# Attention in a transformer layer on one core: the softmax of the first head pair of each step is normalised on GpSimd, which then issues its row transfers in one burst

## The chip, the core and the metric

The kernel runs on one core of a Trainium2 chip. The metric is the device time of one execution in microseconds. Four compute engines work beside each other, each through its own list of instructions in order, bound together by semaphores: TensorE (matmuls, transposes; PE in the profile), VectorE (DVE), ScalarE (ACT) and GpSimd (POOL). SyncE (SP) only issues DMAs. GpSimd issues the indirect row transfers (gather and scatter by a list of row numbers).

## The reference

```python
x = x + 0.5 * ffn(layernorm(x), ...)         # 64 experts, 8 of them per row, plus a shared one
x = x + attention(layernorm(x), P_q, P_k, P_v, P_o)
x = x + 0.5 * ffn(layernorm(x), ...)

def attention(x, P_q, P_k, P_v, P_o):        # x (16, 256, 128), H 16 heads, K = V = 64
    Q = einsum('bmd,hdk->bhmk', x, P_q)
    Kt = einsum('bmd,hdk->bhmk', x, P_k)
    Vt = einsum('bmd,hdv->bhmv', x, P_v)
    logits = where(causal, einsum('bhmk,bhnk->bhmn', Q, Kt) / 8, -inf)
    o = einsum('bhmn,bhnv->bhmv', softmax(logits), Vt)
    return einsum('bhmv,hdv->bmd', o, P_o)
```

All is float32. Of the two expert layers, half of the rows of each (4 of 8 chunks of 512) go a sparse way: their rows are scattered to a table in memory sorted by expert, worked on there in tiles, gathered again (8 rows per row, one of each chosen expert) and added with their weights.

## The kernel before

Three stages follow each other: the first expert layer (`ffn_first`), `attention`, the second expert layer (`ffn_second`). In `attention` there are 64 steps: 16 sequences of 256 rows, by 4 steps of 4 heads, which are two head pairs. An engine's list is made by calling its `slot` for step after step (`run`), so the order on each engine is written out by hand. In slot k, beside step k, work for steps k-1 and k-2 stands:

- TensorE (`slot`): `project_qk` and `project_v` of step k (L1160 to L1162, L1178 to L1180), where `project_v` waits for `oT_done`; `output` of k-2 (L1248); `turn_prob` 0 of k-1 (L1216, waits for the normalised first pair); `score` of the first pair of k (L1195, L1199); `turn_prob` 1 and 2 of k-1 (they wait for the second pair); `score` of the second pair; now and then routing work in the bank of k; `weigh_values` of k-1 (L1231, the o product).
- ScalarE: `exps` of k-1, first then second pair (L1315, L1318), copies of q and k, of the turned prob (L1353), of v.
- VectorE: `copy_o` of k-2 (L1463), `normalise` of both pairs of k-1 (reciprocal L1449, four multiplications L1454 each), now and then a row norm, `maxima` of the first pair of k (L1471, L1472, L1475), routing of the second expert layer's rows (`routing`), `add`: half a tile of the first expert layer's gathered rows is added to x (L533), `maxima` of the second pair of k.
- GpSimd: `gather` of half a tile (four transfers, L516) in steps 0 to 31, `dispatch` of four transfers (L481) from step 49 on, and the row norms' powers (`front_rstd`, `rstd_of`). Behind each transfer `space` sets a small buffer to zero (L140), for nothing but room. GpSimd waits for VectorE's moments in front of a row norm, which comes behind steps 2 and 3 of four mostly, and for `added` in front of a gather whose buffer (three of them) is still in use. Nothing else holds it to the steps.

The gathers of the first layer's 16 tiles are 128 transfers of 128 rows. The dispatches scatter rows for the second layer: 15 of 32 halves here, the others in `ffn_second` behind it.

The lines behind the order of slot k on VectorE:

```python
if k >= 2 and (k - 2 < STEPS or not last):
    copy_o(c, k - 2)
if soft:
    normalise(c, k - 1, 0)
    normalise(c, k - 1, 1)
```

Of the kernel before, what the change touches and what calls it, by code (L numbers as in the profile page):

```python
# [15 lines left out]
P = 128  # L16
# [4 lines left out]
TOPK = 8  # L21
# [124 lines left out]
def router(ctx, nc, tag, order, w, x_all, b, x_rows, f):  # L146
# [317 lines left out]
    def on_gpsimd(pool):  # L464
# [10 lines left out]
        def dispatch(i):  # L475
# [4 lines left out]
            for j in HALVES[half]:  # L480
# [3 lines left out]
                b.space(pool)  # L484
# [20 lines left out]
def combiner(nc, x_all, b, y_rows, r, f, g_buf, gathered, added):  # L505
# [5 lines left out]
    def on_gpsimd(pool):  # L511
        def gather(t, js=range(TOPK)):
            if t >= GBUFS and js[0] == 0:
                pool.wait_ge(added, added_before + TOPK * (t - GBUFS + 1))
            for j in js:
# [3 lines left out]
                b.space(pool)  # L519
# [485 lines left out]
ADD_LAG = 3  # L1005


def attention(nc, w, x_all, banks, psum, rows, b, mix_rows, y_rows, first, second, gathered, added):
# [16 lines left out]
    with ExitStack() as ctx:  # L1025
# [19 lines left out]
        exp_done, inv_done, normed = sem("exp_done"), sem("inv_done"), sem("normed")  # L1045
# [38 lines left out]
        def row_tiles(b):  # L1084
            return slice(b * TB, (b + 1) * TB) if isinstance(b, int) else bass.ds(b * TB, TB)

# [8 lines left out]
        def _(pe):  # L1095
# [106 lines left out]
            def turn_prob(c, k, g, live):  # L1202
                s, _ = at(c, k)
                pe.wait_ge(normed, 2 * s + (1 if g == 0 else 2))
# [185 lines left out]
        def _(dve):  # L1390
# [54 lines left out]
            def normalise(c, k, pair):  # L1445
                s, _ = at(c, k)
                i = k % 2
                dve.wait_ge(exp_done, 2 * s + pair + 1)
                nc.vector.reciprocal(inv[:, i, pair, :, :], mass[:, i, pair, :, :]).then_inc(inv_done, 1)  # L1449
                dve.wait_ge(inv_done, 2 * s + pair + 1)  # L1450
                for h in range(2):
                    o = (2 * pair + h) * NPB
                    for late, (a, b) in enumerate(((o, o + P), (o + P, o + NPB))):
                        m = nc.vector.tensor_scalar(prob[:, a:b], prob[:, a:b],  # L1454
                                                    inv[:, i, pair, late, h:h + 1], None, ALU.mult)
                m.then_inc(normed, 1)
# [27 lines left out]
            def slot(c, k, last):  # L1484
# [5 lines left out]
                if soft:  # L1490
                    normalise(c, k - 1, 0)
                    normalise(c, k - 1, 1)
# [9 lines left out]
                t, half = divmod(k - ADD_LAG, 2)  # L1502
                if 0 <= t < SPARSE * CT:
                    add(t, HALVES[half], chunk_of)
                if live:
                    maxima(c, k, 1)
                if k % QUADS == 1 and b_now + 1 < NB:
                    xT_low(b_now + 1, (k // QUADS + 1) % 2)
# [9 lines left out]
        def _(pool):  # L1518
# [14 lines left out]
            for k in range(STEPS):  # L1533
                if k < 2 * SPARSE * CT:
                    gather(k // 2, HALVES[k % 2])
                if k >= A_DISPATCH:
                    dispatch(k - A_DISPATCH)
                if front_row(k, 6) is not None:
                    front_rstd(front_row(k, 6))
                if moments_row(k) is not None:  # L1540
                    rstd_of(moments_row(k))

# [606 lines left out]
```

## Time and profile before

| | us |
|---|---|
| median of 3 runs | 1772.33 (1764.0 to 1773.72) |
| the profiled execution | 1774.22 |
| its span, from first to last instruction | 1772.5 |
| TensorE busy | 1603.1 |
| VectorE busy | 1210.6 |
| ScalarE busy | 782.4 |
| GpSimd busy | 733.1 |
| attention, within the span | about 565 to 1254 |

The profile is of one execution, taken by the hardware profiler. A line of a group of instructions names the source line, engine, operation, what is written and read, shapes and count, then busy time and the mean of one in ns, then the engine's idle time just before them and what ended it. A timeline row has start and length in us first. A row of the windows has start and end, the length, the busy us of TensorE, its weight loads, VectorE, ScalarE and GpSimd (instructions in brackets), TensorE's granted clock as a share of 2.4 GHz, the DMA share and GB/s. A row of the waits has who waited for whom: us in total, times, the longest. TensorE's ends are modelled. a_oT is the copy of o, a_top the maxima, a_prob the exponentials, a_inv the reciprocals of their sums, a_g the gathered rows, banks the accumulation memory (PSUM) of TensorE.

### The profile page before, as it was taken

To read this page: it belongs to the slowest core of one execution; us is meant where nothing else is said; L and a number is where in the kernel's file an instruction comes from. 1 tells how busy PE (TensorE), PEld (TensorE's weight loads), DVE (VectorE), ACT (ScalarE), POOL (GpSimd) and SP (SyncE) were. 2 spreads that over 40 slices of the span, in tenths; PEclk is the share of its full clock that TensorE was granted. 3 is DMA by queue.
4 is the path that set the end of the run, shared out by engine and by line. 5 is a ranking of instruction groups with operands and counts; after the bars stand their busy time and mean duration, and the time that the engine had idled before them with its cause. 6 is when DMAs were issued, how large, how long until landed. Compare 5 with 4: busy or idle time off the path is not lost. (4 is left out here: it accounts for less than half of the span.)

```text
span 1772.5 us, 27442 instructions
## 1 busy us (share of the span) xinstructions
PE 1603.1 (90%) x8683; PEld 1031.1 (58%) x8683; DVE 1210.6 (68%) x3446; ACT 782.4 (44%) x2105; POOL 733.1 (41%) x1119
## 2 busy tenths in 40 slices
PE   5899999998998898788888998779798999999999
PEld 2344444446887666666666776557345988444443
DVE  4687888663554677877777778655486775668665
ACT  2333232223444666655556776556323544223222
POOL 1000388882001655554420003472686000888850
PEclk9999999998999999999999999999999999999999
DMA  9998455543664110000000000010355676565652
GB/s 189 202 249 219 115 146 146 137 117 95 189 191 120 32 30 25 25 25 22 22 13 1 1 1 19 25 40 13 99 144 135 172 192 166 132 158 130 157 135 60
DMA packets 202044, 181.32 MB, mean 102 GB/s; under 512 B 39408, under 2 KB 154288, under 8 KB 201904
## 3 DMA queue, kind: packets, MB, share of 16 engines
q1 hardware_dynamic: 175056, 132.34, 31.1%
q0 software_dynamic: 16384, 33.59, 6.8%
q10 hardware_dynamic: 10464, 13.63, 2.3%
q8 instruction: 75, 1.23, 0.3%
q14 instruction: 65, 0.53, 0.1%
HBM read 121.83 MB, written 57.67 MB: 101 GB/s over the span
## 5 line engine op out<-in xcount | busy, mean ns | idle before, releaser
L838 ACT ACTIVATE f_hid<-banks 128x512 f32<-128x512 f32 (+1 forms) x264 | 157.6, 597 | 507.2 <-PE banks L798 463.4
L481 POOL DMA_INDIRECT x_rows<-r_xk,r_idx x256 | 266.2, 1040 | 129.2 <-POOLq L1025 47.4
L860 DVE TENSOR_TENSOR f_hid<-banks,f_hid 128x512 f32<-128x512 f32 (+1 forms) x264 | 181.7, 688 | 148.5 <-ACT f_hid L838 132.1
L810 PE MATMUL banks<-f_hid,wd 128*128 128x512 f32 x528 | 272.7, 600 | 10.9 <-DVE f_hid L873 10.9
L794 PE MATMUL banks<-r_xT_d,gu 128*128 128x512 f32 x528 | 275.3, 603 | 4.9 <-DMA wd<-in_L_ffn_We_down 3.2
L798 PE MATMUL banks<-r_xT_d,gu 128*128 128x512 f32 x528 | 273.1, 599 | 0.0
L873 DVE TENSOR_TENSOR f_hid<-f_mix_wide,f_hid 128x512 f32<-128x512 f32 x256 | 175.9, 687 | 31.3 <-DMA f_mix_wide<-mix_rows 29.0
L516 POOL DMA_INDIRECT f_g<-y_rows,r_idx x128 | 130.2, 1018 | 161.8 <-DMA y_rows<-f2q_yq 132.4
L810 PEld LDWEIGHTS banks<-f_hid,wd 128*128 128x128 f32 x528 | 99.8, 192 | 145.0 <-issue 124.1
L516 POOL DMA_INDIRECT a_g<-y_rows,r_idx x128 | 124.5, 973 | 126.8 <-POOLq L1598 105.6
L798 PEld LDWEIGHTS banks<-r_xT_d,gu 128*128 128x128 f32 x528 | 100.6, 191 | 129.5 <-issue 126.8
L140 POOL MEMSET r_spare<- 128x256 f32 x512 | 169.0, 330 | 0.5
L1353 ACT COPY a_probT<-banks 128x512 f32<-128x512 f32 x192 | 107.1, 588 | 138.9 <-PE banks L1216 130.1
L794 PEld LDWEIGHTS banks<-r_xT_d,gu 128*128 128x128 f32 x528 | 96.8, 191 | 119.3 <-issue 111.1
L1471 DVE TENSOR_REDUCE a_top<-banks 128x2 f32<-128x256 f32 x128 | 54.0, 422 | 130.3 <-PE banks L1199 95.6
L1454 DVE TENSOR_SCALAR a_prob<-a_prob,a_inv 128x128 f32<-128x128 f32 (+1 forms) x512 | 138.3, 344 | 4.5
L1195 PE MATMUL banks<-a_kT,a_qT 64*128 64x128 f32 (+1 forms) x1024 | 124.0, 362 | 4.3 <-issue 4.3
L1315 ACT ACTIVATE a_prob<-banks,a_bias 128x128 f32<-128x128 f32 x256 | 98.4, 384 | 63.3 <-DVE a_bias L1475 58.1
L1318 ACT ACTIVATE a_prob<-banks,a_bias 128x256 f32<-128x256 f32 x256 | 126.2, 493 | 0.0
L1216 PE MATMUL banks<-ident,a_prob 128*128 128x128 f32 x768 | 111.4, 281 | 12.4 <-issue 7.3
L1231 PE MATMUL banks<-a_probT,a_v 128*64 128x256 f32 (+1 forms) x1024 | 97.3, 332 | 12.2 <-ACT a_v L1336 9.0
L1216 PEld LDWEIGHTS banks<-ident,a_prob 128*128 128x128 f32 x768 | 93.1, 146 | 25.0 <-issue 15.0
(237 smaller groups left out, 2864.3 us busy)
## 6 DMA issues: line engine op xcount, KB each, us to landing
f_mix_wide<-mix_rows SPq DMA_DIRECT2D x124, 512.0 KB
x_rows<-zero ACTq DMA_DIRECT2D x12, 1024.0 KB, 6.6
f1q_xq<-x_rows SPq DMA_DIRECT2D x48, 256.0 KB, 3.0
y_rows<-f1q_yq SPq DMA_DIRECT2D x48, 256.0 KB, 2.4
f2q_xq<-x_rows SPq DMA_DIRECT2D x48, 256.0 KB, 3.1
y_rows<-f2q_yq SPq DMA_DIRECT2D x48, 256.0 KB, 2.4
x_rows<-r_xk,r_idx POOLq DMA_INDIRECT x256
wd<-in_L_ffn_We_down SPq DMA_DIRECT2D x7, 512.0 KB, 10.6
```

Source lines behind the costliest of these rows:

```text
L140: nc.gpsimd.memset(b.spare[:, :], 0.0).then_inc(spare_cleared, 1)
L481: nc.gpsimd.indirect_dma_start(x_rows[:, :], bass.IndirectOffsetOnAxis(ap=b.idx[:, f, CT * k + t, j:j + 1], axis=0), b.xk[:, k, t, :], Non ...
L516: nc.gpsimd.indirect_dma_start(g_buf[:, t % GBUFS, j, :], None, y_rows[:, :], bass.IndirectOffsetOnAxis(ap=b.idx[:, f, t, j:j + 1], axis=0 ...
L794: nc.tensor.matmul(gate_bank[g % 3][0:rows, :], w["gu"][:, 0, experts, :].rearrange("p e f -> p (e f)"), x, start=True, stop=True)
L798: nc.tensor.matmul(up_bank[g % 3][0:rows, :], w["gu"][:, 1, experts, :].rearrange("p e f -> p (e f)"), x, start=True, stop=True).then_inc( ...
L810: mm = nc.tensor.matmul(acc[:, :], w["wd"][0:rows, 2 * p, :], d.hid[0:rows, g % HIDS, :], start=(p == 0), stop=(p == PAIRS))
L838: nc.scalar.activation(d.hid[0:rows, g % HIDS, :], gate_bank[g % 3][0:rows, :], ACT.Silu)\
L860: nc.vector.tensor_tensor(d.hid[0:rows, g % HIDS, :], up_bank[g % 3][0:rows, :], d.hid[0:rows, g % HIDS, :], ALU.mult).then_inc(gated, 1)
L873: nc.vector.tensor_tensor(d.hid[:, g % HIDS, :], d.mix_wide[:, n % 2, p % SPREAD, :], d.hid[:, g % HIDS, :], ALU.mult).then_inc(weighted, 1)
L1216: mm = nc.tensor.transpose(bank[:, j * P:(j + 1) * P], prob[:, n * P:(n + 1) * P], w["ident"][:, :])
L1318: e = nc.scalar.activation(prob[:, o + P:o + NPB], scores[pair][h][:, P:NPB], ACT.Exp, bias=bias[:, i, pair, 1, h:h + 1], scale=HD ** -0.5 ...
L1454: m = nc.vector.tensor_scalar(prob[:, a:b], prob[:, a:b], inv[:, i, pair, late, h:h + 1], None, ALU.mult)
```

## The change

GpSimd takes the four multiplications that normalise the first pair of each step, in place. VectorE keeps that pair's reciprocal, now behind the second maxima of the same slot (before, it stood one slot later behind `copy_o`), and the whole second pair. `normed` becomes two semaphores. GpSimd's list of a step begins with the normalising of the step before and its row norm, then come three transfers of the gather (four of the dispatch) without the memsets between them. The gather takes 3 transfers a step in place of 4, over 43 steps, and VectorE adds 3 a step in place of 4, in steps 4 to 46 in place of 3 to 34. Outside of attention nothing changes.

```diff
-        def dispatch(i):
+        def dispatch(i, spaced=True):
...
-                b.space(pool)
+                if spaced:
+                    b.space(pool)
...
-        def gather(t, js=range(TOPK)):
+        def gather(t, js=range(TOPK), spaced=True):
...
-ADD_LAG = 3
+GATHER_STEP, ADD_LAG = 3, 4
...
+        def prob_parts(k, pair):
+            for h in range(2):
+                o = (2 * pair + h) * NPB
+                for late, (start, end) in enumerate(((o, o + P), (o + P, o + NPB))):
+                    yield prob[:, start:end], inv[:, k % 2, pair, late, h:h + 1]
+
+        def lists_of(k):
+            return range(max(GATHER_STEP * k, 0), min(max(GATHER_STEP * (k + 1), 0), SPARSE * CT * TOPK))
...
-                pe.wait_ge(normed, 2 * s + (1 if g == 0 else 2))
+                pe.wait_ge(normed_early if g == 0 else normed_late, s + 1)
...
-            def normalise(c, k, pair):
+            def invert(c, k, pair):
                 s, _ = at(c, k)
-                i = k % 2
                 dve.wait_ge(exp_done, 2 * s + pair + 1)
-                nc.vector.reciprocal(inv[:, i, pair, :, :], mass[:, i, pair, :, :]).then_inc(inv_done, 1)
-                dve.wait_ge(inv_done, 2 * s + pair + 1)
-                for h in range(2):
-                    o = (2 * pair + h) * NPB
-                    for late, (a, b) in enumerate(((o, o + P), (o + P, o + NPB))):
-                        m = nc.vector.tensor_scalar(prob[:, a:b], prob[:, a:b],
-                                                    inv[:, i, pair, late, h:h + 1], None, ALU.mult)
-                m.then_inc(normed, 1)
+                nc.vector.reciprocal(inv[:, k % 2, pair, :, :], mass[:, k % 2, pair, :, :]).then_inc(inv_done, 1)
+
+            def normalise_late(c, k):
+                s, _ = at(c, k)
+                invert(c, k, 1)
+                dve.wait_ge(inv_done, 2 * s + 2)
+                for part, scale in prob_parts(k, 1):
+                    m = nc.vector.tensor_scalar(part, part, scale, None, ALU.mult)
+                m.then_inc(normed_late, 1)
...
                 if soft:
-                    normalise(c, k - 1, 0)
-                    normalise(c, k - 1, 1)
+                    normalise_late(c, k - 1)
...
-                t, half = divmod(k - ADD_LAG, 2)
-                if 0 <= t < SPARSE * CT:
-                    add(t, HALVES[half], chunk_of)
+                for i in lists_of(k - ADD_LAG):
+                    add(i // TOPK, (i % TOPK,), chunk_of)
                 if live:
                     maxima(c, k, 1)
+                    invert(c, k, 0)
...
-            for k in range(STEPS):
-                if k < 2 * SPARSE * CT:
-                    gather(k // 2, HALVES[k % 2])
-                if k >= A_DISPATCH:
-                    dispatch(k - A_DISPATCH)
+            def normalise_early(k):
+                pool.wait_ge(inv_done, 2 * k + 1)
+                for part, scale in prob_parts(k, 0):
+                    m = nc.gpsimd.tensor_scalar(part, part, scale, None, ALU.mult)
+                m.then_inc(normed_early, 1)
+
+            def row_rstd(k):
                 if front_row(k, 6) is not None:
                     front_rstd(front_row(k, 6))
                 if moments_row(k) is not None:
                     rstd_of(moments_row(k))
+
+            for k in range(STEPS):
+                if k >= 1:
+                    normalise_early(k - 1)
+                    row_rstd(k - 1)
+                for i in lists_of(k):
+                    gather(i // TOPK, (i % TOPK,), spaced=False)
+                if k >= A_DISPATCH:
+                    dispatch(k - A_DISPATCH, spaced=False)
+            normalise_early(STEPS - 1)
+            row_rstd(STEPS - 1)
```

The list of GpSimd before, behind the row norm of step 7; a_g are transfers of the gather, and the pair of transfer and memset goes on like this for twelve transfers:

```order
L988 TENSOR_TENSOR n_veps<-n_moments,eps 128x2 [waits n_ln_step]
L991 TENSOR_TENSOR n_rstd<-n_veps,minus_half 128x2 [waits n_rstd_step]
L516 DMA a_g<-y_rows,r_idx 128x128 [waits added]
L140 MEMSET r_spare 128x256 [waits spare_cleared]
L516 DMA a_g<-y_rows,r_idx 128x128
```

The same place with the change, from the normalising of step 7 to that of step 8:

```order
L1547 TENSOR_SCALAR a_prob<-a_prob,a_inv 128x128 [waits a_inv_done]
L1547 TENSOR_SCALAR a_prob<-a_prob,a_inv 128x256
L1547 TENSOR_SCALAR a_prob<-a_prob,a_inv 128x128
L1547 TENSOR_SCALAR a_prob<-a_prob,a_inv 128x256
L990 TENSOR_TENSOR n_veps<-n_moments,eps 128x2 [waits n_ln_step]
L993 TENSOR_TENSOR n_rstd<-n_veps,minus_half 128x2 [waits n_rstd_step]
L517 DMA a_g<-y_rows,r_idx 128x128 [waits added]
L517 DMA a_g<-y_rows,r_idx 128x128 x2
L1547 TENSOR_SCALAR a_prob<-a_prob,a_inv 128x128 [waits a_inv_done]
```

The memsets are gone, three transfers stand together, and on either side of them is a wait for a reciprocal of VectorE.

The list of VectorE before, where one slot without routing or row norm meets the next, from the additions to the second pair's first multiplication:

```order
L533 SCALAR_TENSOR_TENSOR x_all<-a_g,r_w,x_all 128x128 [waits added] x4
L1471 TENSOR_REDUCE a_top<-banks 128x2 [waits a_scores_done]
L1472 TENSOR_REDUCE a_top<-banks 128x2
L1475 TENSOR_SCALAR a_bias<-a_top 128x4 [waits a_top_step]
L1463 COPY a_oT<-banks 128x512 [waits a_o_done,a_out_done]
L1449 RECIPROCAL a_inv<-a_mass 128x4 [waits a_exp_done]
L1454 TENSOR_SCALAR a_prob<-a_prob,a_inv 128x128 [waits a_inv_done]
L1454 TENSOR_SCALAR a_prob<-a_prob,a_inv 128x256
L1454 TENSOR_SCALAR a_prob<-a_prob,a_inv 128x128
L1454 TENSOR_SCALAR a_prob<-a_prob,a_inv 128x256
L1449 RECIPROCAL a_inv<-a_mass 128x4 [waits a_exp_done]
L1454 TENSOR_SCALAR a_prob<-a_prob,a_inv 128x128 [waits a_inv_done]
```

And with the change, from the second and third of three additions to the second pair's last multiplication:

```order
L535 SCALAR_TENSOR_TENSOR x_all<-a_g,r_w,x_all 128x128 [waits added] x2
L1483 TENSOR_REDUCE a_top<-banks 128x2 [waits a_scores_done]
L1484 TENSOR_REDUCE a_top<-banks 128x2
L1487 TENSOR_SCALAR a_bias<-a_top 128x4 [waits a_top_step]
L1460 RECIPROCAL a_inv<-a_mass 128x4 [waits a_exp_done]
L1475 COPY a_oT<-banks 128x512 [waits a_o_done,a_out_done]
L1460 RECIPROCAL a_inv<-a_mass 128x4 [waits a_exp_done]
L1467 TENSOR_SCALAR a_prob<-a_prob,a_inv 128x128 [waits a_inv_done]
L1467 TENSOR_SCALAR a_prob<-a_prob,a_inv 128x256
L1467 TENSOR_SCALAR a_prob<-a_prob,a_inv 128x128
L1467 TENSOR_SCALAR a_prob<-a_prob,a_inv 128x256
```

The first pair's reciprocal has moved ahead of the copy of o, its multiplications are gone, and of the two rounds of reciprocal and multiplications behind the copy one is left.

## Rows read from the trace of the kernel before

**Rows 1.** The page, busy time of each engine over the span.
```profile
PE 1603.1 (90%) x8683; PEld 1031.1 (58%) x8683; DVE 1210.6 (68%) x3446; ACT 782.4 (44%) x2105; POOL 733.1 (41%) x1119
```

**Rows 2.** Windows: steps 0-3, 4-31, 32-35, 36-39, 40-43, 44-47, 48-51, 52-55, 56-59.
```profile
565.30:604.40 39.10, 33.75 (x254) 26.03 (x255) 22.34 (x75) 25.07 (x82) 21.80 (x34) 0.91 0.10 29
604.40:919.80 315.40, 262.15 (x2030) 199.23 (x2028) 233.72 (x804) 190.16 (x644) 158.93 (x253) 0.95 0.09 24
919.80:961.00 41.20, 34.14 (x282) 26.24 (x283) 33.71 (x126) 26.66 (x93) 1.76 (x4) 1.00 0.01 2
961.00:997.00 36.00, 34.78 (x292) 27.12 (x292) 27.32 (x100) 26.95 (x93) 1.79 (x4) 1.00 0.01 1
997.00:1035.40 38.40, 36.20 (x303) 28.25 (x302) 30.89 (x117) 28.49 (x100) 1.79 (x5) 1.00 0.00 1
1035.40:1072.00 36.60, 34.46 (x291) 26.75 (x289) 27.72 (x100) 25.49 (x88) 1.30 (x4) 1.00 0.01 2
1072.00:1115.70 43.70, 37.28 (x292) 28.18 (x292) 36.25 (x138) 26.61 (x92) 16.55 (x27) 0.96 0.06 19
1115.70:1158.80 43.10, 35.20 (x277) 26.40 (x278) 24.84 (x83) 26.01 (x88) 21.70 (x34) 0.96 0.08 26
1158.80:1210.10 51.30, 36.30 (x284) 27.16 (x282) 24.56 (x72) 27.17 (x91) 42.50 (x66) 0.97 0.14 44
```

**Rows 3.** Waits of TensorE, then of VectorE, 565 to 1254 us.
```profile
PE banks L1178 <- DVE a_oT L1463: 68.1, 39, 4.4
...
DVE a_top L1471 <- PE banks L1199: 95.6, 65, 5.3
DVE a_top L1471 <- remote: 33.8, 12, 3.8
DVE a_oT L1463 <- remote: 17.9, 10, 2.7
```

**Rows 4.** Timeline: Pool's burst begins; scores end and maxima start, twice.
```profile
1160.03 1.08 POOL L481 DMA_INDIRECT x_rows<-r_xk,r_idx  x1 [0.20 <-issue]
...
1164.95 0.39 PE L1199 MATMUL banks<-mask,ident_b 128*128 128x256 bf16 x2
...
1165.38 0.42 DVE L1471 TENSOR_REDUCE a_top<-banks 128x2 f32<-128x256 f32 x1 [0.83 <-issue]
...
1176.70 0.39 PE L1199 MATMUL banks<-mask,ident_b 128*128 128x256 bf16 x2
...
1180.78 0.42 DVE L1471 TENSOR_REDUCE a_top<-banks 128x2 f32<-128x256 f32 x1 [1.78 <-remote]
```

**Rows 5.** Timeline of TensorE, and a window behind that wait.
```profile
755.32 0.55 PE L1178 MATMUL banks<-pv_hi,n_xT_hi 128*128 128x256 f32 x1 [4.41 <-DVE a_oT L1463]
...
755.30:760.40 5.10, 5.08 (x20) 4.26 (x22) 2.10 (x9) 2.26 (x7) 0.00 (x0) 0.50 0.00 0
```

**Rows 6.** Lines of VectorE by form: 961 to 1072; 1160 to 1206; 604.4 to 919.8.
```profile
L1454 DVE TENSOR_SCALAR a_prob<-a_prob,a_inv 128x256 f32<-128x256 f32 x48 | 16.7, 348 | 0.0
L1454 DVE TENSOR_SCALAR a_prob<-a_prob,a_inv 128x128 f32<-128x128 f32 x48 | 13.6, 284 | 0.8
L1449 DVE RECIPROCAL a_inv<-a_mass 128x4 f32<-128x4 f32 x24 | 4.1, 171 | 0.8 <-ACT a_prob L1318 0.6
...
L1454 DVE TENSOR_SCALAR a_prob<-a_prob,a_inv 128x256 f32<-128x256 f32 x16 | 7.5, 468 | 0.0
...
L533 DVE SCALAR_TENSOR_TENSOR x_all<-a_g,r_w,x_all 128x128 f32<-128x128 f32 x112 | 39.0, 348 | 3.0
```

**Rows 7.** Lines of Pool by form: 604.4 to 919.8, then 0 to 20.
```profile
L516 POOL DMA_INDIRECT a_g<-y_rows,r_idx x112 | 109.0, 973 | 18.8 <-issue 18.7
...
L1817 POOL TENSOR_SCALAR_AFFINE_SELECT mask<-mask 128x256 bf16<-128x256 bf16 x1 | 0.4, 412 | 0.0
L1793 POOL TENSOR_SCALAR_AFFINE_SELECT ident<-ident 128x128 f32<-128x128 f32 x1 | 0.3, 287 | 0.2 <-POOL ident L1791 0.2
```

**Rows 8.** Timeline: maxima and exponentials end, turn of prob; copy of o, turn of prob.
```profile
1226.87 0.17 DVE L1475 TENSOR_SCALAR a_bias<-a_top 128x4 f32<-128x4 f32 x1
...
1226.91 0.25 ACT L1318 ACTIVATION_READ_ACCUMULATOR a_prob<-banks,a_bias 128x1 f32 x1
...
1230.18 0.60 PE L1216 MATMUL banks<-ident,a_prob 128*128 128x128 f32 x4
...
1184.50 0.69 DVE L1463 COPY a_oT<-banks 128x512 f32<-128x512 f32 x1 [2.16 <-remote]
...
1186.98 0.60 PE L1216 MATMUL banks<-ident,a_prob 128*128 128x128 f32 x4
```

More of the change, by code:

```diff
@@ L518, in gather @@
                     bass.IndirectOffsetOnAxis(ap=b.idx[:, f, t, j:j + 1], axis=0)).then_inc(gathered[t % GBUFS], 16)
-                b.space(pool)
+                if spaced:
+                    b.space(pool)
         return gather
@@ L1044, in attention @@
         scores_done, top_step, bias_done = sem("scores_done"), sem("top_step"), sem("bias_done")
-        exp_done, inv_done, normed = sem("exp_done"), sem("inv_done"), sem("normed")
+        exp_done, inv_done = sem("exp_done"), sem("inv_done")
+        normed_early, normed_late = sem("normed_early"), sem("normed_late")
         prob_turned, probT_done = sem("prob_turned"), sem("probT_done")
```

## The prediction, made before the changed kernel was run

> **What bounds the kernel now.** I read the page first, then the attention stretch in groups of four steps, then its waits, then single steps as timelines.
>
> TensorE is busy 90% of the span and VectorE 68% [rows 1]. The change lies in the attention stretch alone, 565 to 1254 us, so I cut that stretch where Pool starts the row norm behind every fourth step and read how long four steps take [rows 2]. The work of four steps is nearly the same everywhere, and the time is not. Steps 36 to 39 take 36.0 us with TensorE busy 34.78: they are TensorE's own work. Steps 40 to 43, with more routing on VectorE, take 38.4; steps 32 to 35, with that routing and 12 additions, 41.2. In none of these three does Pool issue transfers. The seven groups from step 4 to 31, where it does, take 315.4, or 45.1 each; steps 56 to 59, which have neither routing nor additions but 42.50 us of Pool work, take 51.3.
>
> The waits say how this is lost. TensorE's largest wait is for the copy of o on VectorE, 68.1 us in 39 waits [rows 3]. That copy stands on VectorE behind routing, additions and the second maxima of the step. On VectorE one row stands out: 33.8 us in 12 waits of the maxima are ended by something the profile can't name ("remote").
>
> Single steps name it. Pool starts a burst at 1160.03 [rows 4]. Inside its first four transfers VectorE takes up the maxima 0.04 us after TensorE's last score matmul (1164.95 + 0.39 to 1165.38). Beside the twelfth, TensorE's scores are done at 1177.09, and VectorE starts their maxima at 1180.78, beside the fifteenth and 3.7 us later, having been idle for 1.78 of them. I compared the idle waits of VectorE and ScalarE on TensorE like these over the whole stretch: of 58 up to the fifth transfer of a burst none is over 0.1 us, of 82 from the sixth on 61 are over 1 us, of 116 beyond the bursts one is. **So long unbroken bursts of transfers make TensorE's signals reach the others late.** The bursts are long because Pool isn't bound to the steps: it stops only for a row norm, so it issues 4 transfers, then 12 in a row, and 32 in steps 56 to 59.
>
> Where lateness and routing meet, TensorE idles 4.41 us (755.32) and then runs at a granted clock of 0.50, the 1.2 GHz level, for about 5 us [rows 5], so such a stall costs nearly twice.
>
> **The change, part by part.**
>
> *Bursts.* Before, the gathers of several steps run through, with a memset behind each transfer; now each step's three transfers have a wait for `inv_done` on either side (the rows of order above). No burst can be longer than 3 in the gathers and 4 in the dispatches. Unspaced, a transfer costs 0.97 us [rows 7] and 0.17 of issue gap (18.8 us over 112), so 3.4 us for three and 4.6 for four, inside the some 7 us in which the old bursts did no harm (five transfers with their memsets). I price steps without late signals by groups that have no transfers. 12 additions cost 41.2 - 38.4 = 2.8 us in a group [rows 2], 0.23 each, less than the 0.35 that one takes [rows 6], as part of them fits where VectorE waits for the second scores.
>  - Steps 4 to 31: two groups with full routing at 41.2 and five with less at 36.0 + 2.8 = 38.8 make 276.4 against 315.4: -39.0.
>  - Steps 0 to 3: 39.1 against 36.0: -3.1.
>  - Steps 52 to 55 and 56 to 59: 43.1 and 51.3 against 36.0 each: -7.1 and -15.3. VectorE has little or nothing of routing there.
>  - Steps 48 to 51 are heavy with placing on VectorE (36.25 busy of 43.7): 0.
>
> *Additions.* 128 before and after, but 3 a step over steps 4 to 46 in place of 4 over 3 to 34. Steps 32 to 35 keep 12. Steps 36 to 39 and 40 to 43 get 12 each, 44 to 46 get 8: 32 x 0.23 = +7.5. The last transfer of a tile is issued at least one step ahead of the tile's first addition, so I let no addition wait for data.
>
> *Normalising on Pool.* VectorE loses two multiplications of 348 and two of 284 ns a step [rows 6], 1.26 us. I cost this at no gain: they stand between the copy of o and the first maxima, and VectorE is idle before those maxima in nearly every step (95.6 + 33.8 us in 77 waits [rows 3]). What covers them is TensorE's path from the copy of o to the first scores. On Pool, nothing of this form is in the trace. From below I take VectorE's own 1.3 us; the nearest rows, which read, compute and write, are the select of 128x128 at 287 ns and the one of 128x256, in bf16, at 412 [rows 7], 2 x (287 + 412) = 1.4 us; from above four times what a transfer takes it, 3.9. I take 1.4, as the selects are the same kind of pass over the same columns. It starts about 0.2 us after the second maxima and TensorE needs it for the first turn of prob: at 1230.18 where the maxima ended at 1227.04 [rows 8], so there are 2.9 us; where TensorE has waited for the copy of o, about 2.5 (0.69 for the copy that ends at 1185.19, then 1.8 to the turn at 1186.98 [rows 8]). So it costs nothing, and a price up to 2.5 would not either. Pool's own step is then 1.4 + 3.4, in some steps with a row norm of about 1 us, in the last ones 1.4 + 4.6: under the 9.0 us of a step in the quickest group, so Pool is ready for the next `inv_done`. If it weren't, every following turn of prob would be late.
>
> *The reciprocal.* The one of the first pair (171 ns [rows 6], some 0.2 with its gap) moves ahead of the copy of o, where 39 waits of TensorE end: 39 x 0.2 = +7.8. Its own wait, for the exponentials of the first pair, is next to nil: even in the light step of [rows 8] they end at 1227.16, 0.12 behind VectorE's maxima.
>
> *The second pair* starts when its exponentials are there, as before. VectorE's 128x256 multiplication takes 348 ns where Pool rests and 468 beside bursts [rows 6]; the second pair may pay 0.2 us a step for Pool beside it, hidden behind the score matmuls ahead of the second turn.
>
> Sum: -39.0 - 3.1 - 7.1 - 15.3 + 7.5 + 7.8 = -49.2 us. Against the profiled execution, 1774.2 us, that is 1725; the median of the runs was 1.9 lower, so I forecast **1723 us**. The stage behind attention starts earlier by the same amount and has the same 68 row transfers left to issue, so nothing is given back there.
>
> **Rivals.**
> *A. The signals stay late.* If what counts is how densely transfers are issued, a transfer each 1.13 us in place of 1.46 could bring lateness within three or four. For it: only spaced bursts are in the trace. Against: the stops for row norms, shorter than a step, were enough for the next burst to begin harmlessly, and now every burst has a stop behind it. Half of the 61.4 us kept lost gives 1754, all of it 1785.
>
> *B. Pool's normalising is late (slower than before).* Each us above 2.5 goes into all 64 steps through the turn of prob; from 2.5 + 49/64 = 3.3 us on the change loses. At 3.9 us: 1.4 x 64 = +90 in place of nothing, +41 in all, so 1813. For it: no such operation is in the trace, and VectorE's multiplications slow beside Pool's bursts. Against: the selects.
> The Trainium skill speaks against this change: Perfetto Trace Analysis, Optimizing Scalar/DVE Operations, says that work moved between VectorE and GpSimd may not help, as they share a port; SBUF — State Buffer, SBUF: two separate sides, makes this an exclusive lock per instruction. The 348 against 468 ns agree in direction. By these and the twofold price of GPSIMD Engine Reference, Engine selection, an estimate for Pool is 2 x 1.26 + 1.26 behind VectorE's second pair = 3.8 us, and the sum would be -49 + 1.3 x 64 = +34, 1806.
>
> *C. VectorE's relief counts after all.* If the 1.26 us were on the path at each of the 39 waits, another 49 us would go: 1674. For it: VectorE is busy 33.71 of 41.2 us in steps 32 to 35. Against: the idle time ahead of the first maxima.
>
> **The numbers.** Mine 0.74, A 0.15 (two thirds of it still faster), B 0.07, C 0.04. My case alone reaches from 1700 (additions absorbed, slow-clock stretches gone in full, reciprocal hidden) to 1745 (additions at their full 0.35, the first four steps unchanged, dispatches of four late by a transfer). The range 1700 to 1757 takes in A's half and leaves out B, C and A's rest. A measurement of this kernel can tell about 0.5% from no change, here 9 us: faster 0.86, same 0.06, slower 0.08.
>
> **What would show it.** Right: idle waits of VectorE named "remote" gone; steps 56 to 59 near 36 us; steps 4 to 31 near 39.5 a group; steps 36 to 47 some 8 to 10 us longer in all; the clock at 1.00 nearly throughout; four Pool multiplications in 1.1 to 2 us, and no wait of TensorE for a_prob of the first pair. Wrong: TensorE waiting at the turn of prob for Pool (B), maxima starting over 1 us behind their scores (A), or TensorE's wait for the copy of o below 20 us (C).

## The result, and the profile with the change

The change took **1751.14 us** (median of 10 runs, 1746.93 to 1755.28) against 1773.28 us of the kernel before (10 runs, 1764.0 to 1780.21): a ratio of 0.9873, with a 95% interval of 0.9853 to 0.9894. The forecast was 1723 us, within 1700 to 1757. The sign is right, but the gain is 22 us where I forecast 49 to 50. The profiled execution took 1748.14 us, with a span of 1746.4 against 1772.5.

The page's busy times:

```profile
PE 1598.5 (92%) x8683; PEld 1018.4 (58%) x8683; DVE 1160.5 (66%) x3190; ACT 778.2 (45%) x2105; POOL 871.8 (50%) x1187
```

Against [rows 1] VectorE is busy 50 us less and Pool 139 us more. The next fence has windows of the changed kernel: steps 0 to 3, 4 to 31, 32 to 35, 36 to 39, 40 to 43, 44 to 47, 48 to 51, 52 to 55 and 56 to 59, with columns as in [rows 2].

```profile
566.00:603.70 37.70, 33.40 (x252) 25.00 (x251) 18.99 (x59) 25.51 (x88) 22.37 (x28) 0.90 0.08 22
603.70:891.50 287.80, 254.23 (x2028) 190.09 (x2028) 199.94 (x664) 187.94 (x645) 183.04 (x226) 0.99 0.07 20
891.50:935.50 44.00, 37.41 (x293) 28.08 (x292) 31.34 (x109) 27.00 (x93) 25.92 (x33) 0.96 0.07 19
935.50:976.60 41.10, 35.95 (x292) 26.86 (x291) 28.77 (x95) 26.92 (x93) 26.04 (x33) 1.00 0.07 20
976.60:1020.60 44.00, 37.18 (x290) 27.72 (x288) 31.11 (x109) 26.99 (x94) 21.03 (x27) 0.96 0.05 13
1020.60:1063.00 42.40, 36.13 (x293) 27.33 (x294) 28.61 (x95) 27.02 (x94) 14.21 (x21) 1.00 0.00 1
1063.00:1107.10 44.10, 36.31 (x294) 27.04 (x293) 32.41 (x121) 26.34 (x92) 25.47 (x31) 1.00 0.06 19
1107.10:1145.10 38.00, 34.99 (x287) 26.16 (x285) 21.95 (x66) 26.59 (x93) 28.66 (x34) 1.00 0.11 32
1145.10:1182.50 37.40, 35.12 (x286) 26.33 (x287) 20.97 (x56) 26.17 (x92) 28.91 (x35) 1.00 0.09 29
```

Steps 56 to 59 fell from 51.3 [rows 2] to 37.4 us, near the 36 forecast. Steps 4 to 31 fell by 27.6 and not by 39, and steps 36 to 47 grew from 111.0 to 127.5, by 16.5 where 8 to 10 were forecast. Something costs time in every step, whether it has additions or not. The waits from 565 to 1240 us name it (who waited for whom: us in total, times, the longest):

```profile
DVE a_top L1483 <- PE banks L1211: 123.5, 69, 6.0
...
PE banks L1190 <- DVE a_oT L1475: 53.2, 41, 2.9
...
PEld banks L1228 <- POOL a_prob L1547: 46.0, 57, 3.5
...
PE banks L1228 <- POOL a_prob L1547: 21.9, 35, 3.3
```

The maxima's waits named "remote" [rows 3] are gone, and of the copy of o's 17.9 us of them 1.3 is left. The profile gives that name only to a signal that came about 1.5 us or more behind the end of what sent it (the least late of the kernel before is 1.55); smaller delays stand under TensorE's own name. Counted from TensorE's modelled ends, 86 of 260 maxima and copies in attention for which VectorE or ScalarE sat idle began over 0.15 us late before, by up to 5.4. With the change it is 12 of 209, by up to 1.6, none of them beside the gathers. TensorE's wait for the copy of o is 53.2 us, where it was 68.1. New is the turn of prob (L1228) that waits for Pool's multiplications, 35 times on TensorE and 57 times on its weight loads. Pool's lines by form, over the same stretch, have the reason:

```profile
L1547 POOL TENSOR_SCALAR a_prob<-a_prob,a_inv 128x256 f32<-128x256 f32 x128 | 124.0, 969 | 0.0
L1547 POOL TENSOR_SCALAR a_prob<-a_prob,a_inv 128x128 f32<-128x128 f32 x128 | 77.0, 601 | 197.0 <-DVE a_inv L1460 194.4 <-issue 2.6
```

The four multiplications of a step take 2 x (601 + 969) = **3.14 us**. I took 1.4, and said that up to 2.5 nothing would be lost. The timeline of one of the last, light steps shows one round:

```profile
1208.01 0.18 DVE L1460 RECIPROCAL a_inv<-a_mass 128x4 f32<-128x4 f32 x1 [0.37 <-issue]
...
1208.29 3.17 POOL L1547 TENSOR_SCALAR a_prob<-a_prob,a_inv 128x128 f32<-128x128 f32 x4 [0.87 <-DVE a_inv L1460]
1208.38 0.69 DVE L1475 COPY a_oT<-banks 128x512 f32<-128x512 f32 x1 [0.19 <-PE banks L1243]
...
1209.84 1.38 DVE L1467 TENSOR_SCALAR a_prob<-a_prob,a_inv 128x128 f32<-128x128 f32 x4
...
1211.52 0.66 PE L1228 MATMUL banks<-ident,a_prob 128*128 128x128 f32 x4 [0.45 <-POOL a_prob L1547]
```

Pool starts 0.1 us behind the reciprocal and ends at 1211.46; TensorE, done with everything else, takes up the turn 0.06 us later, having idled for 0.45. VectorE, whose work on the second pair starts 1.5 us after Pool's and lies beside it, takes 1.38 us for its own four.

### The profile page after: what moved, and what is told of

The parts are those of the page before. It is cut to its first block and busy times, and to the rows that moved or that the text cites. A ratio compares the mean times of both kernels' runs of the same rounds, so it can differ in the third digit from the quotient of the medians.

```text
span 1746.4 us, 27254 instructions
## 1 busy us (share of the span) xinstructions
PE 1598.5 (92%) x8683; PEld 1018.4 (58%) x8683; DVE 1160.5 (66%) x3190; ACT 778.2 (45%) x2105; POOL 871.8 (50%) x1187
## 5 line engine op out<-in xcount | busy, mean ns | idle before, releaser
L1547 POOL TENSOR_SCALAR a_prob<-a_prob,a_inv 128x128 f32<-128x128 f32 (+1 forms) x256 | 198.3, 785 | 197.0 <-DVE a_inv L1460 194.4
L796 PEld LDWEIGHTS banks<-r_xT_d,gu 128*128 128x128 f32 x528 | 96.9, 191 | 118.7 <-issue 110.7
L1228 PE MATMUL banks<-ident,a_prob 128*128 128x128 f32 x768 | 110.4, 281 | 24.2 <-POOL a_prob L1547 21.9
L1228 PEld LDWEIGHTS banks<-ident,a_prob 128*128 128x128 f32 x768 | 87.2, 143 | 48.9 <-POOL a_prob L1547 46.0
L140 POOL MEMSET r_spare<- 128x256 f32 x324 | 106.7, 329 | 0.2
```

Source lines behind the costliest of these rows:

```text
L140: nc.gpsimd.memset(b.spare[:, :], 0.0).then_inc(spare_cleared, 1)
L796: nc.tensor.matmul(gate_bank[g % 3][0:rows, :], w["gu"][:, 0, experts, :].rearrange("p e f -> p (e f)"), x, start=True, stop=True)
L1228: mm = nc.tensor.transpose(bank[:, j * P:(j + 1) * P], prob[:, n * P:(n + 1) * P], w["ident"][:, :])
L1547: m = nc.gpsimd.tensor_scalar(part, part, scale, None, ALU.mult)
```

## The experiments

**What was to be told apart.** Theory 1: Pool's 3.14 us are longer than their cover of 2.5 to 2.9 us (the time from Pool's start, behind the reciprocal, until TensorE needs the first pair), and the rest goes into all 64 steps. Rivals: the reciprocal that moved ahead of the copy of o costs it (theory 2 of the expectations); or the additions, spread over more steps, do (theory 3); or the late signals were worth less than forecast; or what VectorE and Pool share costs it, whichever multiplications Pool does. (In the expectations of kernels that are about bursts, theory 1 is the prediction's step on bursts.) Each kernel is compared with the kernel before on its own chip; there were three chips besides the first, and the kernel before took 1796.9, 1797.2 and 1770.4 us on them.

### All multiplications back on VectorE

`normalise_first` has the first pair's reciprocal and its four multiplications, on VectorE, in their old place.

```diff
                 if soft:
+                    normalise_first(c, k - 1)
                     normalise_late(c, k - 1)
...
                     maxima(c, k, 1)
-                    invert(c, k, 0)
...
                 pool.wait_ge(inv_done, 2 * k + 1)
-                for part, scale in prob_parts(k, 0):
-                    m = nc.gpsimd.tensor_scalar(part, part, scale, None, ALU.mult)
-                m.then_inc(normed_early, 1)
```

> The changed kernel with the first pair normalised on VectorE again, at its old place behind the copy of o and with its reciprocal there; GpSimd still waits for that reciprocal in front of its three unspaced transfers. Theory 1 (the price on Pool, 3.1 us for the four multiplications against the 1.4 I took, is what is missing) and theory 2 (the first pair's reciprocal and its wait stand ahead of the copy of o) both say about 1720 to 1730. Theory 3 (the additions spread over more steps cost what is missing) says 1745 or more. TensorE's waits for a_prob of Pool are gone, no late signals.

Measured: 1727.57 us (1722.44 to 1728.13), 0.9631 of the kernel before [0.9597, 0.9666]. With the short bursts and the three additions of the change, but nothing normalised on Pool, it is 24 us faster than the change (1751.14 on the first chip; 21 against the 1748.71 measured below on a third). Steps 36 to 47 take 118.7 us, 7.8 more than before, which is what the additions were forecast to cost there. So the additions aren't what is missing. Theories 1 and 2 said the same here and are told apart by the next two kernels.

This kernel also shows late signals in bursts of three:

```profile
642.66 0.39 PE L1211 MATMUL banks<-mask,ident_b 128*128 128x256 bf16 x2
...
643.78 0.42 DVE L1491 TENSOR_REDUCE a_top<-banks 128x2 f32<-128x256 f32 x1 [1.53 <-PE banks L1211]
```

The scores are done at 643.05 us, beside the last of three transfers, and VectorE, idle for 1.53 us, takes them up 0.73 us later. Counted like this, 70 of 185 such waits are over 0.15 us late, 35 of them beside the gathers by up to 1.1 us, the others beside the dispatches of four by up to 2.1. The expectation "no late signals" didn't hold.

### Half of Pool's multiplications left out

```diff
-                for part, scale in prob_parts(k, 0):
+                for part, scale in list(prob_parts(k, 0))[:2]:
                     m = nc.gpsimd.tensor_scalar(part, part, scale, None, ALU.mult)
```

> The changed kernel, but Pool multiplies only the first head of the first pair; the second head stays unnormalised (that part of the computation is left out). Theory 1: Pool's work of 1.6 us is inside the cover of 2.5 to 2.9 us, TensorE's 21.9 us of waits for it go and more with them, 1720 to 1730. Theory 2 and 3: within 5 us of the changed kernel, 1746 to 1753.

The second head of each first pair stays unnormalised here. Measured: 1721.88 us (1719.85 to 1728.3), 0.9605 [0.9564, 0.9646], and TensorE has no wait for Pool. This is what theory 1 said, and far from the 1746 to 1753 of theories 2 and 3. The reciprocal stands ahead of the copy of o here, as in the change. TensorE's wait for that copy here, then in the kernel above, with the reciprocal behind the copy:

```profile
PE banks L1190 <- DVE a_oT L1475: 52.9, 42, 2.9
...
PE banks L1190 <- DVE a_oT L1483: 44.7, 35, 2.8
```

The early reciprocal goes with 8 us more of this wait. Over steps 4 to 47 this kernel takes 437.0 us and the one above 434.2. So its place costs something, some 3 us in these 44 steps, though far too little to be what is missing. The two kernels differ in VectorE's multiplications too, so this price isn't exact.

### The reciprocal back behind the copy of o

```diff
                 if soft:
+                    invert(c, k - 1, 0)
                     normalise_late(c, k - 1)
...
                     maxima(c, k, 1)
-                    invert(c, k, 0)
```

> The changed kernel with the first pair's reciprocal behind the copy of o again, Pool still normalising. Theory 1: Pool starts 0.7 to 0.9 us later in a step, and TensorE waits that much longer for the first turn of prob in most steps: slower than the changed kernel by 30 to 55 us. Theory 2: faster than it by 8 us or more.

Measured: 1815.13 us (1812.4 to 1820.57), 1.0129 [1.0089, 1.0168], 1.3% slower than the kernel before. Pool starts later, so more of its 3.14 us is uncovered. TensorE's waits, 565 to 1300 us:

```profile
PE banks L1228 <- POOL a_prob L1547: 84.1, 60, 3.3
PE banks L1190 <- DVE a_oT L1475: 50.3, 37, 2.8
```

60 waits at the turn of prob in place of 35, and hardly less at the copy of o. The early place of the reciprocal is worth some 64 us (1815.1 less the change's 1751.1 on another chip), more than the 30 to 55 I expected, and without it the change would be slower than the kernel before.

### The bursts alone

The kernel before, with Pool held in each step at the first pair's reciprocal of the step before; four transfers a step with their memsets, additions and normalising as they were:

```diff
             for k in range(STEPS):
+                if k >= 1:
+                    pool.wait_ge(inv_done, 2 * k - 1)
                 if k < 2 * SPARSE * CT:
```

> The kernel before with one thing added: Pool waits for the first pair's reciprocal of the step before in front of each step's four spaced transfers. If long unbroken bursts make TensorE's signals late, this alone gives most of the 61 us that I put on bursts: 1715 to 1735, steps 56 to 59 near 36 us, no wait of VectorE ended by something unnamed. If the pace or number of transfers made them late, it stays above 1760.

Measured: **1719.26 us** (1718.14 to 1722.31), 0.9582 [0.9548, 0.9616]. One wait a step, nothing moved, gives more than the whole change. VectorE's waits of this kernel, 565 to 1240 us, have no "remote" left (by TensorE's ends 35 of 202 idle waits are still over 0.15 us late, by up to 1.45):

```profile
DVE a_top L1471 <- PE banks L1199: 87.5, 73, 3.0
DVE a_oT L1463 <- PE banks L1231: 13.3, 17, 3.1
```

### The kernel before and the change once more, on another chip

> The kernel before once more, to have its trace beside the experiments on their chip, where it took 1797 us and not 1773. Theory 1 (late signals of TensorE in long bursts are what bursts cost): the groups of steps with long bursts (steps 4 to 31, 56 to 59) carry the extra time, so 'remote' waits of VectorE are above the 51.7 us of the profile read for the prediction, and steps 36 to 47 take the same 111 us. Rival (the whole program runs slower on this chip): steps 36 to 47 and the expert layers are longer by 1.3% as well.

> The changed kernel once more, on the chip of the experiments. If the chip alone adds to bursts of the kernel before, the change takes about 1751 us here as well, and its ratio to the kernel before is about 0.974 to 0.987. If the chip adds to everything, 1775 and 0.987.

Measured: 1800.99 us for the one traced execution of the kernel before, whose median of seven on this chip is 1797.19, and 1748.71 (1746.22 to 1755.66) for the change, 0.9743 [0.9697, 0.9789]. VectorE's waits of the kernel before on this chip, 565 to 1280 us:

```profile
DVE a_top L1471 <- remote: 58.4, 14, 6.0
DVE a_oT L1463 <- remote: 27.5, 13, 4.4
```

They were 33.8 and 17.9 us [rows 3]. Steps 36 to 47, without transfers, take 110.9 us on either chip, to 0.1 us, and what follows attention 523.5 and 520.5. So the late signals cost some 24 us more here, and the change, which has hardly any of them, takes the same time on both to 0.2% (by the traces its attention takes 660.1 and 665.3 us). Its gain is 1.3% on one chip and 2.6% on another, and the kernel before makes the difference.

### Two and three multiplications on Pool, the others on VectorE

```diff
-                pe.wait_ge(normed_early if g == 0 else normed_late, s + 1)
+                if g == 0:
+                    pe.wait_ge(normed_early, s + 1)
+                    pe.wait_ge(normed_mid, s + 1)
+                else:
+                    pe.wait_ge(normed_late, s + 1)
...
                 if soft:
+                    dve.wait_ge(inv_done, 2 * (k - 1) + 1)
+                    for part, scale in list(prob_parts(k - 1, 0))[2:]:
+                        m = nc.vector.tensor_scalar(part, part, scale, None, ALU.mult)
+                    m.then_inc(normed_mid, 1)
                     normalise_late(c, k - 1)
...
-                for part, scale in prob_parts(k, 0):
+                for part, scale in list(prob_parts(k, 0))[:2]:
                     m = nc.gpsimd.tensor_scalar(part, part, scale, None, ALU.mult)
```

> The change, but Pool normalises the first head of the first pair only (two multiplications, 1.57 us by the changed kernel's trace), and VectorE the second head, behind the copy of o. Nothing is left out. Theory 1 (Pool's 3.14 us are late by some 0.4 to 0.6 us a step): with 1.57 us on Pool and 0.63 to 0.7 on VectorE both halves lie inside the cover of 2.5 to 2.9 us, so no wait of TensorE for Pool, and 1722 to 1730 us, level with all of it on VectorE (1727.6). Rival (any multiplication on Pool slows VectorE through what they share, and that decides): 1740 or more.

The other kernel has `[:3]` and `[3:]`:

> The change, but Pool does three of the first pair's four multiplications (0.60 + 0.97 + 0.60 = 2.17 us by the changed kernel's trace) and VectorE the fourth. Nothing is left out. Theory 1 (a cover of 2.5 to 2.9 us, and all above it goes into each step): level with two on Pool, 1720 to 1728. Rival (each multiplication on Pool costs its share of the 25 us that four of them cost over two): about 1736.

Measured: two on Pool 1723.85 us (1721.48 to 1724.38), 0.9597 [0.9558, 0.9636]; three on Pool 1719.24 us (1715.55 to 1720.35), 0.9708 [0.9676, 0.9741] of a kernel before that takes 1770.4 on that chip. Two against four is on one chip: 1723.85 against 1748.71. The rival of what VectorE and Pool share said 1740 or more for two on Pool, and falls. The third multiplication costs nothing, the fourth some 25 to 32 us: a step in the curve, as the theory has it, and no slope. Pool's lines with three, 565 to 1240 us:

```profile
L1556 POOL TENSOR_SCALAR a_prob<-a_prob,a_inv 128x128 f32<-128x128 f32 x128 | 78.8, 616 | 223.3 <-DVE a_inv L1465 222.9 <-issue 0.3
L1556 POOL TENSOR_SCALAR a_prob<-a_prob,a_inv 128x256 f32<-128x256 f32 x64 | 62.4, 974 | 0.0
```

That is 2 x 0.62 + 0.97 = 2.21 us a step. TensorE's waits in the same kernel:

```profile
PE banks L1191 <- DVE a_oT L1480: 52.1, 40, 2.9
...
PE banks L1233 <- POOL a_prob L1556: 2.4, 1, 2.4
```

One wait for Pool is left of 35. Attention takes 627.5 us here (first copy of q to the end of the output's last matmuls) and 660.1 with the change: 32.6 us in 64 steps, 0.51 a step. With 3.14 us of work this puts the cover at some 2.6 us, inside the 2.5 to 2.9 of the prediction.

### How long, and how dense, a burst may be

The kernel before without the memsets behind attention's transfers, Pool not held to the steps:

```diff
-                    gather(k // 2, HALVES[k % 2])
+                    gather(k // 2, HALVES[k % 2], spaced=False)
...
-                    dispatch(k - A_DISPATCH)
+                    dispatch(k - A_DISPATCH, spaced=False)
```

> The kernel before without the memsets behind the row transfers of attention; Pool isn't bound to the steps, so up to 12 and 32 transfers follow each other without room. Theory 1 (the number of transfers in an unbroken burst decides): as long bursts as before, so signals stay late and it takes within 15 us of the kernel before. Rival 1 (how dense the transfers are decides): slower than before by 15 us or more. Rival 2 (the memsets' own writes cause the lateness): the late signals go, and it takes 1735 or less.

Measured: 1874.37 us (1873.49 to 1877.39), 1.0439 [1.0396, 1.0482], 77 us slower. My theory that the number in a burst alone decides fell: density counts too. The memsets don't cause the lateness either, as it grew without them. The timeline has TensorE, Pool and VectorE around one copy of o in the last long burst:

```profile
1245.44 1.52 PE L1233 MATMUL banks<-a_probT,a_v 128*64 128x256 f32 x16 [1.56 <-ACT a_v L1338]
...
1251.30 0.95 POOL L481 DMA_INDIRECT x_rows<-r_xk,r_idx  x1 [0.30 <-issue]
...
1279.57 0.69 DVE L1465 COPY a_oT<-banks 128x512 f32<-128x512 f32 x1 [27.59 <-remote]
...
1280.40 0.55 PE L1180 MATMUL banks<-pv_hi,n_xT_hi 128*128 128x256 f32 x1 [31.43 <-DVE a_oT L1465]
```

The product that this copy takes up was done at 1245.44 + 1.52 = 1246.96 us. VectorE takes it up at 1279.57, 32.6 us later, and 27 us after the end of the last transfer of this burst in Pool's trace; TensorE idles 31.43 us for that copy.

Then two steps of Pool for one gate, so eight transfers with their memsets (the first edit), and a gate in each step without memsets (the second):

```diff
             for k in range(STEPS):
+                if k >= 2 and k % 2 == 0:
+                    pool.wait_ge(inv_done, 2 * k - 1)
```

```diff
+                if k >= 1:
+                    pool.wait_ge(inv_done, 2 * k - 1)
                 if k < 2 * SPARSE * CT:
-                    gather(k // 2, HALVES[k % 2])
+                    gather(k // 2, HALVES[k % 2], spaced=False)
```

> The kernel before with Pool held at the first pair's reciprocal in every second step, so bursts are 8 transfers with their memsets. Theory 1 (signals go late from about the sixth transfer of a burst): between the gate in each step (1719) and the kernel before (1773 to 1797), at about 1735 to 1760, with some 'remote' waits of VectorE. Rival (any gate lets the queue drain, so eight do no harm): 1725 or less.

> The kernel before with Pool held in every step, and the memsets behind the transfers left away: bursts of four without room. Theory 1 (four are too few for late signals however dense they are): within 8 us of the spaced ones, 1712 to 1728. Rival A (density brings lateness into four, as it made long bursts dearer by 77 us): 1735 or more.

Measured: bursts of eight 1747.78 us (1738.57 to 1755.45), 0.985 [0.9808, 0.9892]; bursts of four without room 1735.51 us (1729.7 to 1738.42), 0.9804 [0.977, 0.9837]. With eight, signals are late again; the copy of o, for one, in VectorE's waits from 565 to 1240 us:

```profile
DVE a_oT L1463 <- remote: 22.5, 13, 3.0
```

With four unspaced, the idle waits named "remote" add up to 3.4 us in attention, where the gate with spaced transfers has none. The time is just what the rival said, 1735 or more, 16 us above the gate with spaced transfers. But of these 16 only 4.1 lie in attention by the two traces (641.3 against 637.2 us), the profiled spans are 7.3 apart, and the chips differ. By TensorE's ends 68 of 207 idle waits are over 0.15 us late without memsets, 35 of 202 with them, so density makes more signals late at four as well. By how much it costs time isn't settled.

### Two on Pool, with the old transfers and additions

```diff
-GATHER_STEP, ADD_LAG = 3, 4
+GATHER_STEP, ADD_LAG = 4, 3
...
-                    gather(i // TOPK, (i % TOPK,), spaced=False)
+                    gather(i // TOPK, (i % TOPK,))
...
-                    dispatch(k - A_DISPATCH, spaced=False)
+                    dispatch(k - A_DISPATCH)
```

> Two of the four multiplications on Pool, two on VectorE, with four transfers a step with their memsets and the additions as in the kernel before (four a step, lag 3). Pool's step is then 1.57 + 5.8 + up to 1 = 8.4 us under a step of 9.0, hardly any room. Theory 1: Pool stays in time, and VectorE's relief of two multiplications doesn't count, so about 1719 to 1726, no better than the gate alone (1719). Rival (VectorE's relief counts where it is busiest): 1714 or less. Third: Pool comes late to the next step's multiplications after row norms, 1730 or more.

Measured: 1719.15 us (1717.05 to 1721.29), 0.9703 [0.9669, 0.9737], level with three on Pool on the same chip (1719.24), and with the gate alone on another. Pool isn't late. By the whole time two multiplications fewer on VectorE show no gain. By the traces attention takes 628.3 us here and 637.2 with the gate alone, while it begins at 568.7 and 563.9 us of the span, on two chips. Only 1 of 176 idle waits is over 0.15 us late here, against 35 of 202 with the gate alone, so what attention gains can't be put down to VectorE's relief.

## Why the prediction was wrong in size

**The step that failed** is the price of the four multiplications on Pool: "I take 1.4, as the selects are the same kind of pass over the same columns." They took 3.14 us. I had bounded them by 1.3 and 3.9, and named 3.3 as the point from which the change loses; the truth lay nearer the upper end, and I took the value near the lower, from an operation of another kind. The range held the time all the same, but by its margin for other cases: what happened isn't the case that I called likeliest. It was rival B's mechanism at a price short of break-even: by its own working (3.14 - 2.5) x 64 = 41 us, against 32.6 measured, since the cover is nearer to 2.6 than to 2.5. The estimate by the Trainium skill in rival B, 3.8 us and 1806, had the better price for the multiplications and the wrong sign of the change. Two things in it didn't hold. The twofold price of GPSIMD Engine Reference, Engine selection, is that of operations with two inputs, and the page puts those with one at roughly line rate; this one reads one tile and a column of scalars, and measured 2.1 and 2.8 times. And the 1.26 us behind VectorE's second pair weren't there: Pool starts 0.1 us behind the reciprocal.

**The other terms.** The kernel with three multiplications on Pool is the change without that loss. Its groups of steps, beside those of the other two, each measured from the start of one copy of q to that four steps on (so up to 1.6 us off the windows above; the last group runs to the end of attention):

| steps | before | change | three on Pool | three on Pool less before | forecast, bursts and additions |
|---|---|---|---|---|---|
| 0 to 3 | 38.4 | 37.7 | 35.1 | -3.3 | -3.1 |
| 4 to 31 | 315.2 | 287.8 | 273.8 | -41.4 | -39.0 |
| 32 to 35 | 41.4 | 44.0 | 42.5 | +1.1 | 0 |
| 36 to 47 | 110.9 | 127.5 | 120.7 | +9.8 | +7.5 |
| 48 to 51 | 43.7 | 44.1 | 42.5 | -1.2 | 0 |
| 52 to 55 | 44.0 | 38.0 | 36.7 | -7.3 | -7.1 |
| 56 to 59 | 51.3 | 37.4 | 34.9 | -16.4 | -15.3 |
| 60 to 63 | 40.2 | 43.7 | 41.1 | +0.9 | 0 |

 - **Bursts:** the sum is right in sign, place and size, its cause only in part. In the whole of attention the three on Pool take 57.6 us less than the kernel before by the traces; forecast were 57.0 without the reciprocal, 49.2 with it. What I put down to late signals in steps 4 to 31 is of two parts, as my 38.8 and 41.2 us were groups with 12 additions while those of before have 16. The gate alone, still with 16, takes 287.2 us there, a gain of 28. All on VectorE with three additions and three transfers takes 272.9: the other 14 come with the fourth addition and the fourth transfer of each step, 0.5 us a step. With two multiplications on Pool the same step from four to three is worth 12.1 (285.9 and 273.8). A burst of three takes 3.9 us, not 3.4, as the gap between unspaced transfers is 0.30 us and not 0.17.
 - **Additions:** +7.5 forecast; in steps 36 to 47 they cost 7.8 us with all on VectorE (118.7 against 110.9) and 9.8 with three multiplications on Pool, where the reciprocal stands early. The 0.23 each was right for one of three in a step that had none. It was too little for the fourth with its transfer.
 - **The reciprocal:** +7.8 forecast. TensorE's wait for the copy of o fell from 68.1 [rows 3] to 53.2 us with the change, but it is 44.7 where the reciprocal stands behind the copy and nothing is normalised on Pool. Steps 4 to 47 put its price at some 3 us. It is there, and its size isn't settled.
 - **VectorE's second pair:** 1.38 us in the light step, where the four take 1.01 with all of it on VectorE. It pays 0.4 us rather than 0.2, and it lies beside other work, as the kernel with three shows.
 - **Rival A** (late signals in short bursts) didn't decide the time, but its mechanism is there. In the change no wait beside the gathers is over 0.15 us late (2 on another chip, by up to 0.6), and the 12 late ones are beside the dispatches of four. With everything on VectorE, signals beside bursts of three are late by up to 1.1 us, and with two on Pool three maxima beside the dispatches of four wait 6.9 us for signals 1.5 us late. Also the prediction's count has no wait over 0.1 us up to the fifth transfer, but there is one: beside a fourth, TensorE ends at 691.80 us and ScalarE starts at 692.53.
 - **Rival C** (VectorE's relief counts) doesn't show in the whole time: 1719.15 us with two multiplications moved away and 1719.26 with none, on two chips.
 - Of what I said would show the case right, the "remote" waits, the 36 us of steps 56 to 59 and the clock near 1.00 in most groups came; the 39.5 us a group of steps 4 to 31 (41.1 on the mean), the 8 to 10 us of steps 36 to 47 (16.5), the 1.1 to 2 us on Pool and the missing wait of TensorE for Pool did not.

## What to carry to other kernels

Where one piece of work moves to an engine and the margin is 1.1 us wide (1.4 taken, 2.5 covered), an operation of another kind is no price for it: read the same operation on that engine, or let the forecast stand in the middle of its bounds. Split such work by the cover: two or three of these multiplications fit beside TensorE and were free, the fourth cost more than 25 us. And look at what an unbound engine does to the others' signals before moving work off it; here one wait a step, with all work left in place, gained as much in the whole time as any arrangement tried, 4% on one chip.

## What the runs showed of the hardware that was not expected

 - Pool's multiplication of a 128x128 and a 128x256 tile by a column of scalars, in float32, takes 601 and 969 ns on the mean, VectorE's 284 and 348 [rows 6]: 2.1 and 2.8 times. Most of this is Pool's own pace: where VectorE's multiplications don't lie beside them, in the kernel with half left out, they take 607 and 918.
 - The two engines slow each other. In the change Pool's first large multiplication of a step is never beside one of VectorE's and takes some 917 ns; the second always is, and in 41 of 64 steps it takes 1012 to 1168. VectorE's large one rises from 348 to 457 ns on the mean.
 - The Trainium skill, SBUF — State Buffer, SBUF: two separate sides, has the port pair that VectorE and GpSimd share as an exclusive lock, which for some operations of VectorE one engine holds for a whole instruction while the other is blocked. The trace shows mostly less than a whole instruction of waiting: some 170 ns on Pool's side in those 41, 109 on the mean on VectorE's.
 - TensorE's signals come late to the other engines when row transfers follow each other unbroken: by up to 5.4 us in bursts of 12 to 32 transfers with memsets between them (9.8 on another chip), by up to 33 us without memsets. Where each step has a stop behind its three or four transfers, the waits named "remote" add up to 0 to 8.7 us in all of attention, and the delays reach 2.1 us. How many come late differs between arrangements of the same four spaced transfers: 35 of 202 with the gate alone, 1 of 176 with two multiplications in front of them. Why the signals are held was not found; the runs show only that number and density both count.
 - The price of it differs between chips (attention 685 us on one and 710 on another, for the same kernel), while the change takes the same time to 0.2% on two (1751.1 and 1748.7).
